# Inverse norms in nine VectorE steps instead of GpSimd's power, with the rotation ahead of the normalisation

### Which function is being tuned?

```python
q, k, v = jnp.split(shift_tokens(x) @ Wqkv[i], 3, -1)      # 16 heads of 64
q = l2norm(q) * q_scale[i]                                 # t / max(norm(t), 1e-12)
k = l2norm(k) * k_scale[i]
q = q * cos * scale + rotate_half(q) * sin * scale
k = k * cos * inv + rotate_half(k) * sin * inv             # inv = 1 / scale
out = local_attention(q, k, v)                             # softmax(8 q k^T) v in windows
```

### Which lines change?

The inverse root is no longer GpSimd's power of -0.5. VectorE computes it for queries and keys together (128x32) in nine dependent steps: a floor, a seed from the bits of the number, and two polynomial steps, whose constant factor (-3/16) is put into the rotation tables. These steps are put one by one between VectorE's other operations. Queries and keys are now rotated without being normalised; GpSimd multiplies by the cosine table and adds the query's two halves, VectorE adds the key's, and VectorE then normalises both into a new buffer, `ready`, from which TensorE turns them. Both of these, and the key's sum, stand behind the softmax's reciprocals. The scratch space for dynamic DMA is set to 4096.

```diff
-    out = np.stack([cos * scale, sin * scale, cos / scale, sin / scale])
+    out = np.stack([cos * scale, sin * scale, cos / scale, sin / scale]) * ROOT_SCALE
...
 # GpSimd
-            def root(g, s, j):
-                pool.wait_ge(ssq_out, 2 * g + j + 1)
-                hold(PARTS + 2 * s + j)
-                pool.tensor_scalar(ssq_floor[:, j], ssq[:, j], NORM_FLOOR, None, ALU.max).then_inc(floor_out, 1)
-                pool.wait_ge(floor_out, 2 * g + j + 1)
-                pool.tensor_tensor(rnorm[:, s % 2, j], ssq_floor[:, j], minus_half[:], ALU.pow).then_inc(rnorm_out, 1)
+            def own_rows(it, s, j):
+                g = it * NT + s
+                pool.wait_ge(sq_out, 2 * g + j + 1)
+                pool.wait_ge(turned_out, 2 * g + j + 1)
                 row = table[:, bass.ds(it // BATCH, 1), 2 * j, s, :].rearrange("p o d -> p (o d)")
                 pool.tensor_tensor(qk_rows(s, j), qk_rows(s, j), heads(row, H), ALU.mult).then_inc(own_out, 1)
+            def rope_q(it, s):
+                pool.wait_ge(own_out, 2 * (it * NT + s) + 1)
+                pool.tensor_tensor(qk_rows(s, 0), qk_rows(s, 0), turned[:, 0], ALU.add).then_inc(rope_out[0], 1)
...
 # VectorE
+            def root(g, s, n):
+                if n:
+                    dve.wait_ge(root_out, ROOT_STEPS * g + n)
+                else:
+                    dve.wait_ge(ssq_out, 2 * (g + 1))
+                if n == 0:
+                    ins = dve.scalar_tensor_tensor(out=root_x[:], in0=ssq[:, s % 2], scalar=NORM_FLOOR, in1=ssq[:, s % 2], op0=ALU.max, op1=ALU.max)
+                if n == 1:
+                    ins = dve.scalar_tensor_tensor(out=root_y[:].bitcast(I32), in0=root_x[:].bitcast(I32), scalar=-0.5, in1=root_seed[:],
+                                                   op0=ALU.mult, op1=ALU.add)
+                if n == 2:
+                    ins = dve.tensor_tensor(root_t[:], root_y[:], root_y[:], ALU.mult)
+                if n in (3, 7):
+                    ins = dve.tensor_tensor(root_t[:], root_t[:], root_x[:], ALU.mult)
+                if n == 4:
+                    ins = dve.scalar_tensor_tensor(out=root_t[:], in0=root_t[:], scalar=-10.0 / 3, in1=root_t[:], op0=ALU.add, op1=ALU.mult)
+                if n == 5:
+                    ins = dve.scalar_tensor_tensor(out=root_z[:], in0=root_t[:], scalar=5.0, in1=root_y[:], op0=ALU.add, op1=ALU.mult)
+                if n == 6:
+                    ins = dve.scalar_tensor_tensor(out=root_t[:], in0=root_z[:], scalar=9.0 / 64, in1=root_z[:], op0=ALU.mult, op1=ALU.mult)
+                if n == 8:
+                    ins = dve.scalar_tensor_tensor(out=rnorm[:].rearrange("p j h -> p (j h)"), in0=root_t[:], scalar=-3.0, in1=root_z[:],
+                                                   op0=ALU.add, op1=ALU.mult)
+                ins.then_inc(root_out, 1)
+            def rope_k(g, s):
+                dve.wait_ge(own_out, 2 * g + 2)
+                dve.tensor_tensor(qk_rows(s, 1), qk_rows(s, 1), turned[:, 1], ALU.add).then_inc(rope_out[1], 1)
+            def scaled(g, s, j):
+                dve.wait_ge(rope_out[j], g + 1)
+                dve.wait_ge(root_out, ROOT_STEPS * (g + 1))
+                if not isinstance(g, int) or g:
+                    dve.wait_ge(k_turn if j else q_turn, 2 * g)
+                dve.tensor_tensor(ready[:, j], qk_rows(s, j), each(rnorm[:, j], DH), ALU.mult).then_inc(rotary_out, 1)
...
 # VectorE's sequence of one tile
                     if ahead:
-                        unit_rows(g + 1, ns, 0)
                         rotated(nit, ns, 0)
-                        unit_rows(g + 1, ns, 1)
+                    root_step(0)
+                    if ahead:
+                        rotated(nit, ns, 1)
+                    root_step(1)
                     if s == 2 and not first:
                         ffn_normed(f)
-                    if ahead:
-                        rotated(nit, ns, 1)
                     if ahead2:
-                        norms(g + 2, 0)
+                        norms(g + 2, s, 0)
+                    root_step(2)
...
-                    softmax_top(g)
-                    if ahead:
-                        rotary_sum(g + 1, ns, 0)
+                    top(g, 0)
+                    root_step(3)
+                    top(g, 1)
+                    root_step(4)
+                    below_top(g, 0)
+                    root_step(5)
+                    below_top(g, 1)
+                    root_step(6)
                     if s == 3 and not first:
                         ffn_product(f, 1)
                         ffn_product(f, 2)
                     if ahead2:
-                        norms(g + 2, 1)
+                        norms(g + 2, s, 1)
+                    root_step(7)
+                    row_sum(g, 0)
+                    root_step(8)
+                    row_sum(g, 1)
+                    for j in range(2):
+                        row_inverse(g, j)
                     if ahead:
-                        rotary_sum(g + 1, ns, 1)
-                    row_sums(g)
+                        rope_k(g + 1, ns)
+                        for j in range(2):
+                            scaled(g + 1, ns, j)
...
 # TensorE
-                        ins = pe.transpose(turn_ps[:, j, m * P:(m + 1) * P], turned[:, c, pair, :].rearrange("p h d -> p (h d)"), ident[:])
+                        ins = pe.transpose(turn_ps[:, j, m * P:(m + 1) * P], ready[:, c, pair, :].rearrange("p h d -> p (h d)"), ident[:])
```

More of the change, by code:

```diff
@@ L20 @@
 F32R = mybir.dt.float32r
+I32 = mybir.dt.int32
 P = 128
@@ L42 @@
 MASKED = -2.0 ** 100
+ROOT_SEED = float(0x5f3759df)
+ROOT_SCALE = -3.0 / 16
 def rope_tables():
@@ L138, in build @@
         squares = sb("squares", [P, 2, H, DH])
-        ssq = sb("ssq", [P, 2, H])
-        ssq_floor = sb("ssq_floor", [P, 2, H])
-        rnorm = sb("rnorm", [P, 2, 2, H])
+        ssq = sb("ssq", [P, 2, 2 * H])
+        root_seed = sb("root_seed", [P, 2 * H])
+        root_x = sb("root_x", [P, 2 * H])
+        root_y = sb("root_y", [P, 2 * H])
+        root_z = sb("root_z", [P, 2 * H])
+        root_t = sb("root_t", [P, 2 * H])
+        rnorm = sb("rnorm", [P, 2, H])
         unit = sb("unit", [P, 4, H, DH])
         turned = sb("turned", [P, 2, H, DH])
+        ready = sb("ready", [P, 2, H, DH])
         q_diag = sb("q_diag", [P, PAIRS, 4, 2 * WIN])
@@ L237, in build @@
         x_copied, xT_ps, shift_out = sem("x_copied"), sem("xT_ps"), sem("shift_out")
-        qkv_ps, sq_out, ssq_out, floor_out, rnorm_out, unit_out = (
-            sem(n) for n in ("qkv_ps", "sq_out", "ssq_out", "floor_out", "rnorm_out", "unit_out"))
-        raw_out, own_out, turned_out, rotary_out = sem("raw_out"), sem("own_out"), sem("turned_out"), sem("rotary_out")
+        qkv_ps, sq_out, ssq_out, root_out = (sem(n) for n in ("qkv_ps", "sq_out", "ssq_out", "root_out"))
+        raw_out, own_out, turned_out, rotary_out, rope_out = sem("raw_out"), sem("own_out"), sem("turned_out"), sem("rotary_out"), [sem("rope_q_out"), sem("rope_k_out")]
         q_turn, k_turn, p_turn, q_out, k_out, p_out = (sem(n) for n in ("q_turn", "k_turn", "p_turn", "q_out", "k_out", "p_out"))
@@ L258, in build @@
         LAST = DEPTH * BATCH - 1
-        SETUP_POOL, SETUP_DVE, SETUP_B = 4, 7, 3
+        SETUP_POOL, SETUP_DVE, SETUP_B = 5, 7, 3
+        ROOT_STEPS = 9
         ALL_GROUPS = BATCH * GROUPS
@@ L457, in _ @@
             pool.memset(minus_half[:], -0.5).then_inc(setup_pool, 1)
+            pool.memset(root_seed[:], ROOT_SEED).then_inc(setup_pool, 1)
             pool.memset(a_v, 0.0).then_inc(setup_pool, 1)
@@ L536, in _ @@
             pool.wait_ge(tables_out, N_TABLES)
-            def root(g, s, j):
-                pool.wait_ge(ssq_out, 2 * g + j + 1)
-                hold(PARTS + 2 * s + j)
-                pool.tensor_scalar(ssq_floor[:, j], ssq[:, j], NORM_FLOOR, None, ALU.max).then_inc(floor_out, 1)
-                pool.wait_ge(floor_out, 2 * g + j + 1)
-                pool.tensor_tensor(rnorm[:, s % 2, j], ssq_floor[:, j], minus_half[:], ALU.pow).then_inc(rnorm_out, 1)
-            def unrotated(it, s, j):
-                pool.wait_ge(unit_out, 2 * (it * NT + s) + j + 1)
-                pool.wait_ge(turned_out, 2 * (it * NT + s) + j + 1)
+            def own_rows(it, s, j):
+                g = it * NT + s
+                pool.wait_ge(sq_out, 2 * g + j + 1)
+                pool.wait_ge(turned_out, 2 * g + j + 1)
                 row = table[:, bass.ds(it // BATCH, 1), 2 * j, s, :].rearrange("p o d -> p (o d)")
                 pool.tensor_tensor(qk_rows(s, j), qk_rows(s, j), heads(row, H), ALU.mult).then_inc(own_out, 1)
+            def rope_q(it, s):
+                pool.wait_ge(own_out, 2 * (it * NT + s) + 1)
+                pool.tensor_tensor(qk_rows(s, 0), qk_rows(s, 0), turned[:, 0], ALU.add).then_inc(rope_out[0], 1)
             def divide(g):
@@ L571, in sequence @@
                         copy_rows(it + 1)
```

(59 more changed lines are left out.)

### Where does the old version spend its time?

The page is one execution under the profiler, slowest core; times in us unless marked ns, Lnnn a source line. Parts: engine busy times, 40 slices in busy tenths (PEclk is TensorE's granted clock), DMA queues, the critical chain, the costliest instruction groups (busy, mean ns, idle before and its releaser), DMA issues.

```text
span 2232.9 us, 57004 instructions
## 1 busy us (share of the span) xinstructions
PE 1923.5 (86%) x21376; PEld 1471.9 (66%) x21376; DVE 1898.8 (85%) x2825; ACT 1608.5 (72%) x2775; POOL 1811.3 (81%) x1275
## 2 busy tenths in 40 slices
PE   5899876989898998889888989988898989899883
PEld 3455435767676777577666767776776767677762
DVE  6778648889889989899898899898998988998963
ACT  4667656778777777777787777777777877777760
POOL 3633229999999898989999998989899999989861
PEclk7999978999999999999999999998999999999986
DMA  2000011011101111111011011111110110111110
GB/s 74 2 3 1 25 32 36 23 29 39 53 26 41 43 30 53 35 40 34 28 37 55 26 41 43 28 55 35 40 34 28 34 58 26 40 42 27 33 35 24
DMA packets 56471, 77.44 MB, mean 35 GB/s; under 512 B 30184, under 2 KB 38440, under 8 KB 56360
## 3 DMA queue, kind: packets, MB, share of 16 engines
q1 hardware_dynamic: 56360, 76.26, 11.9%
HBM read 20.47 MB, written 2.10 MB: 10 GB/s over the span
## 4 chain that ended last, share of the span: by engine, by line
PE 33%; DVE 26%; issue 19%; ACT 10%; POOL 10%; DVEq 1%; SPq 0%; DMA 0%; ACTq 0%; POOLq 0%
PE ffn_ps L1519 7%; DVE ssq L838 4%; DVE rowmax L867 4%; DVE turned L860 4%; PE ffn_ps L1552 3%; DVE unit L844 3%; PE score_ps L1503 3%; POOL rnorm L546 2%; PE turn_ps L1458 2%; PE proj_ps L1442 2%; ACT unit L1102 2%; PE proj_ps L1444 2%; PE proj_ps L1443 2%; DVE gelu L895 2%; PE ffn_ps L1331 2%
## 5 line engine op out<-in xcount | busy, mean ns | idle before, releaser
L546 POOL TENSOR_TENSOR rnorm<-ssq_floor,minus_half 128x16 f32<-128x16 f32 x192 | 571.2, 2975 | 16.0
L553 POOL TENSOR_TENSOR unit<-unit,table 128x1024 f32<-128x1024 f32 x192 | 491.3, 2569 | 95.0 <-DVE turned L854 95.0
L1102 ACT ACTIVATE unit<-proj_ps 128x512 f32<-128x512 f32 x384 | 219.4, 600 | 210.4 <-PE proj_ps L1444 194.5
L854 DVE TENSOR_TENSOR turned<-unit,table 128x1024 f32<-128x1024 f32 x192 | 296.7, 1545 | 69.0 <-PE turn_ps L1458 47.1
L844 DVE TENSOR_TENSOR unit<-unit,rnorm 128x1024 f32<-128x1024 f32 x192 | 312.3, 1626 | 23.1 <-POOL rnorm L546 23.0
L559 POOL TENSOR_TENSOR probs<-probs,rrow 128x512 f32<-128x512 f32 x192 | 305.9, 1613 | 13.7 <-DVE rrow L879 13.7
L1442 PE MATMUL proj_ps<-wqkv_hi,shift_lo 128*128 128x512 f32 x576 | 273.9, 476 | 33.0 <-POOL wqkv_lo L518 26.5
L860 DVE TENSOR_TENSOR turned<-turned,unit 128x1024 f32<-128x1024 f32 x192 | 269.3, 1403 | 0.0
L1458 PE MATMUL turn_ps<-ident,turned 128*128 128x128 f32 x1536 | 218.8, 282 | 45.2 <-DVE turned L860 17.4
L1458 PEld LDWEIGHTS turn_ps<-ident,turned 128*128 128x128 f32 x1536 | 179.6, 144 | 100.5 <-DVE turned L860 37.1
L1142 ACT ACTIVATE probsT<-turn_ps 64x512 f32<-64x512 f32 x384 | 227.7, 593 | 19.7 <-PE turn_ps L1468 14.6
(11 more groups left out here) (144 smaller groups left out, 4214.8 us busy)
## 6 DMA issues: line engine op xcount, KB each, us to landing
v_odd<-v_even SPq DMA_DIRECT2D x96, 384.0 KB, 3.5
v_odd<-v_even SPq DMA_DIRECT2D x72, 128.0 KB, 3.4
gelu<-in_wqkv SPq DMA_DIRECT2D x14, 256.0 KB, 3.4
wo_s<-in_wo SPq DMA_DIRECT2D x6, 512.0 KB, 3.3
gelu<-in_wqkv SPq DMA_DIRECT2D x6, 512.0 KB, 3.8
f_shift<-xmid SPq DMA_DIRECT2D x24, 128.0 KB
f_shift<-xmid SPq DMA_DIRECT2D x24, 127.0 KB
w_s<-in_w SPq DMA_DIRECT2D x6, 384.0 KB, 4.0
```

The costliest lines, as they stand in the source:

```text
L546: pool.tensor_tensor(rnorm[:, s % 2, j], ssq_floor[:, j], minus_half[:], ALU.pow).then_inc(rnorm_out, 1)
L553: pool.tensor_tensor(qk_rows(s, j), qk_rows(s, j), heads(row, H), ALU.mult).then_inc(own_out, 1)
L854: dve.tensor_tensor(turned[:, j].rearrange("p h (s d) -> p h s d", s=2), odd_half(qk_rows(s, j), H), row.broadcast_to([P, H, 2, WIN]), ALU ...
```

### How long did it take before?

| | |
|---|---|
| time, median of three | 2233.92 us |
| profiled execution: time and span | 2232.9 us |
| busy share of the span: TensorE, VectorE, ScalarE, GpSimd | 86%, 85%, 72%, 81% |
| busy in the 500 us from 1000 to 1500 us: TensorE, VectorE, ScalarE, GpSimd | 450.2, 455.2, 381.4, 460.9 us |
| mean granted TensorE clock in that stretch | 0.96 of full |
| GpSimd's power (L546), 192 times | 2975 ns each |
| GpSimd's multiplication by the cosine table (L553), 192 times | 2569 ns each |
| VectorE: normalisation (L844), rotation (L854), rotary sum (L860), sum of squares (L838) | 1626, 1545, 1403, 1208 ns each |
| VectorE in that stretch: row maximum, subtraction, row sum of 128x512 | 684, 681, 674 ns each |
| VectorE's waits for GpSimd's inverse norms | 23.0 us in all |
| VectorE's rotation waiting for TensorE's turn | 47.1 us in all |

### What was expected?

VectorE was taken to bound the layers before, and the order, a 16.5 to 18 us loop, to decide afterwards. At 3.3 us more per batch element, times 24, 80 us were added: 2315 us, range 2195 to 2410.

### Faster or slower?

Change in run time: +14.7%.

The changed kernel takes 2562.95 us (median of four runs, 2561.28 to 2572.52) against 2234.57 us for the kernel before in the same comparison: a ratio of 1.1473, with a 95% interval of 1.1451 to 1.1495. That is 328 us slower, outside the predicted range.

The account below looks back on a forecast made before the run.

Parts of the forecast that it names:

- VectorE bounds the layers, and freeing GpSimd is worth little: In the layers, tile starts lie 19.0 us apart with little VectorE idle; freeing GpSimd alone is worth only 23 us.
- The nine steps cost 0.1 to 0.2 us each, so that VectorE's busy time stays about the same: On VectorE per tile, nine small steps add 0.9 to 1.8 us and one 1.4 us sum goes: busy time about unchanged.
- From a tile's first row maximum to the normalised query it takes 9.4 to 11 us: Softmax to query: second scores, sums, reciprocals, key's sum and first normalisation make 9.4 us, up to 11 while GpSimd divides.
- From there to the next first row maximum it takes 7 us, and 2.4 to 4 us for what else the tile holds: TensorE's turn to next first maximum: 10.5 us with wo, about 7 without; three tiles add 3.5, 2.4 and 3.9 us.
- The late place of the normalisation makes a loop that sets the period: Query is ready only behind row sums, reciprocals, key's sum and normalisation, making a loop of 16.5 to 18 us.
- The big operations beside the division take up to 2.1 us: On VectorE, the two big operations before query is ready take nearer 2.1 than 1.2 us while GpSimd divides.
- The power on GpSimd counted only as GpSimd's time: On GpSimd, two powers of 3.0 us per tile keep it nearly full; removing them frees it, alone worth only 23 us.
- The sum: Per batch element, 80 to 85 us against 77 now; 3.3 us more is taken, times 24 elements: 80 us.

### Why the prediction missed its range

The direction (slower) was right, and so was the mechanism that was named as deciding, a loop through the late normalisation; its size was not, and VectorE's added work was taken for nothing: 80 us were forecast and 328 us measured. Two steps failed.

- **VectorE bounds the layers, and freeing GpSimd is worth little.** Not refuted, and not tried alone. In 500 us of the kernel before, VectorE was busy 455, TensorE 450 and GpSimd 461 us; with 409 us less work on GpSimd in all, the changed kernel is slower.
- **The nine steps cost 0.1 to 0.2 us each, so that VectorE's busy time stays about the same.** This step failed. They cost 0.50 us on average, 434 us in all (4.5 us per tile, where 0.9 to 1.8 was forecast), against 157 us saved on the rotary sums. An undisturbed step is 0.18 us, as forecast, but the seed step takes 2.27 us and the next 0.76 us on average, because they wait beside a GpSimd instruction. The price came from the reciprocal's 0.20 us, an operation with one operand; the trace before already held the warning that the big operations with two operands took 1.21 or 2.06 us depending on GpSimd, and the forecast used it for the big ones only. With seven of the nine steps left out the kernel took 2448 us, 115 less.
- **From a tile's first row maximum to the normalised query it takes 9.4 to 11 us.** Right, at the lower end: 9.3 us on average over the tiles between 700 and 2000 us.
- **From there to the next first row maximum it takes 7 us, and 2.4 to 4 us for what else the tile holds.** This is the other step that failed, and the larger one. That is some 10.5 us on average, and 13.5 us were measured. In the tile at 1264 us the query was ready at 1264.6 and the next row maximum began at 1277.9: ScalarE's squares arrived at 1273.5, and only behind them did VectorE go through a sum of squares, a step slowed to 1.3 us, the residual and the shift rows, 4.4 us in all. The 3 us forecast too little per tile are some 290 us over the 96 tiles. Most of it isn't the steps: with seven of the nine left out this part still took 12.7 us, VectorE was busy no longer than in the kernel before (1899 us), and the kernel took 2448 us, over 210 us too long.
- **The late place of the normalisation makes a loop that sets the period.** Right for the changed kernel, where TensorE waits 331 us for the normalised queries, but not for the order alone: the kernel before with its two rotary sums moved behind the row sums and reciprocals, so that the query was ready after 6.7 us, took 2230.7 us, unchanged. And putting the place back in the changed kernel gave only 2540.5 us, since VectorE was then full (477 of 500 us).
- **The big operations beside the division take up to 2.1 us.** Right: 2.01 us. Holding the division back brought them to 1.22 us and the kernel to 2461 us.
- **The power on GpSimd counted only as GpSimd's time.** The forecast saw in it a filled engine and not a harmless neighbour. Under a power of 2.93 us VectorE's operations kept their 1.2 us. With the power gone and a GpSimd addition of 2.36 us new, the feed-forward normalisation runs beside a multiplication and this addition: its four instructions took 5.24 us at 1203 us, against 3.15 in the kernel before, and all of them 131.8 us against 73.3, though the diff doesn't touch them.
- **The sum.** The forecast took 3.3 us more per batch element, the lowest end of its own 80 to 85 us against 77.

The main cause of the measured outcome: the change made the way from one tile's first row maximum to the next longer, from 19.2 to 22.8 us, by two things that each hold it there. One is VectorE's nine steps, which wait for GpSimd's instructions. The other is the query that becomes ready 9.3 us after the row maximum instead of 4.3, with 13.5 us of turn, output projection, key's projection, squares and VectorE's own work behind it. Removing seven steps alone gave 2448 us, restoring the place alone 2540.5 us, both 2330.8 us: the steps are worth 115 us with the late place and 210 with the early one, the place 22 us with the nine steps and 117 without seven of them. VectorE's busy time, which grew by 299 us, is therefore only a part of the cause. Within the late normalisation GpSimd's division beside it is worth 102 us: with the division held back the kernel took 2461 us.

The last 94 us stay open. In the kernel with both edits VectorE was busy 1896 us, as before, and idle 427 us instead of 334, mostly waiting for ScalarE's squares (147 us, 5.6 before) and GpSimd's sum (53 us). The feed-forward normalisation grew by 94 us in that kernel (73.3 to 167.6 us), but that the equal size is more than chance isn't shown.

TensorE's granted clock also fell, from a mean of 0.96 to 0.90 of its 2.4 GHz in the stretch from 1000 to 1500 us. In the tile at 1264 us, after TensorE had waited 2.5 us for the query, its turn took 1.97 us at a granted 0.50, the lower of its two levels; before, it took 1.03 us at 1.00. Over 700 to 2000 us a transpose of the turn took 166 ns of busy time instead of 141 and an instruction of the output projection 146 instead of 121. With 16 of each per tile that is 0.8 us per tile, so an estimate of at most 78 us of the 328; no run separates it. The smaller scratch space for DMA wasn't tried alone either; the DMA moved 77.3 MB instead of 77.4 and has 1% of the chain that ended last.

### What carries over to other kernels?

Before moving work from GpSimd to VectorE, ask what each GpSimd instruction does to VectorE while it runs, not only how long it is: here VectorE's operations with two operands kept their 1.2 us under a power of 2.9 us, and a step of 0.18 us took 1.2 us beside an addition of 2.4 us. Price a short VectorE step by where it stands beside GpSimd's long ones (0.18 us alone, 2.4 us beside a multiplication), and put such steps where GpSimd idles. Measure a loop in both of its halves: the half with the moved instruction was forecast well here, the way back was not. When a loop and a full engine both hold a kernel, undo both at once before judging either.

### What did the runs show of the hardware that was not expected?

- A VectorE step over 128x32 with two operands in SBUF took 0.18 us alone and 2.37 us beside a GpSimd multiplication of 2.8 us. The sum of squares, a reduction with one operand, kept 1.21 us in every kernel.
- GpSimd's power over 128x16 (2.93 us) left VectorE's two-operand operations at 1.2 us, though it reads SBUF too.
- It acts both ways: with VectorE's rotary sums running, GpSimd's mark of one element per partition took 1.27 us, and 0.20 us without.
- Delaying GpSimd's two divisions by over 2 us per tile made the kernel 102 us faster.
- After a wait of 2.5 us TensorE's turn ran at a granted clock of 0.50 and took 1.97 us instead of 1.03. Not every such wait did this: in the kernel before with its rotary sums moved back, turns behind waits of 1.7 and 2.8 us took 1.09 us.
